# Expert gate and up products with the weights as the stationary side, loaded per item

## The diff under test

Gate and up weights of an item's expert are loaded by SyncE from HBM into one of 16 places (`held`, in tiles that attention no longer uses) on the same semaphore as the item's rows. TensorE uses them as the stationary operand with the transposed rows as the moving one, so gate and up come out with the hidden features on the partitions; the product of silu and up is then already the transposed operand that the down product takes. Two waits and some orders move with it: gate and up now follow two items behind the row transpose, and VectorE makes the hidden product after the index row.

```diff
+        held = [t[:, b // 2, (b % 2) * HALF:(b % 2 + 1) * HALF] for t in (QF, XNT) for b in range(4)]
+        held += [t[:, b // 2, 2 * (b % 2):2 * (b % 2) + 2, :].rearrange("p t c -> p (t c)") for t in (KF, XN) for b in range(4)]
...
+            def load_weights(j, at):
+                sp.dma_start(held[j], w_ffn[:, bass.ds(at[j], 2 * EXP_DIM)]).then_inc(xs[j], 16)
+
             def load(it, at):
+                w = weights(it)
                 for j in range(BODY):
                     if j % 2 == 0:
 
                         sp.wait_ge(s_acc, it * BODY + (j + 2 - BODY))
                     sp.dma_start(XS[:, j, :], routed[bass.ds(at[j], P), :]).then_inc(xs[j], 16)
+                    load_weights(j, w)
...
+            sp.wait_ge(t_table, 2)
+            w = weights(0)
+            sp.wait_ge(b_num, NQ)
+            sp.wait_ge(a_q, NQ)
+            for j in range(8):
+                load_weights(j, w)
...
-            for j in range(FIRST, BODY):
+            for j in range(FIRST, 8):
                 sp.dma_start(XS[:, j, :], routed[bass.ds(at[j], P), :]).then_inc(xs[j], 16)
+            for j in range(8, BODY):
+                sp.dma_start(XS[:, j, :], routed[bass.ds(at[j], P), :]).then_inc(xs[j], 16)
+                load_weights(j, w)
...
-            def item_t(n, j, rows=True, hid=True):
-                a, b = (0 if rows else 1), (2 if hid else 1)
-                act.wait_ge(s_T, n + 1)
-                nc.scalar.copy(xhT[:, j % 2, a:b, :], pXH[j % 2][:, a:b, :]).then_inc(s_xhT, 1)
+            def item_t(n, j):
+
+                nc.scalar.copy(xT[:, j % 4, :], pXG[j % 2][:, 0, :]).then_inc(s_xT, 1)
...
             def hidden(n, j):
+                dve.wait_ge(s_up, n + 1)
                 dve.wait_ge(s_silu, n + 1)
-                nc.vector.tensor_tensor(h[:, j % 2, :], pGU[j % 2][:, EXP_DIM:2 * EXP_DIM], sg[:, j % 2, :],
+                nc.vector.tensor_tensor(h[:, j % 4, :], pU[j % 2], sg[:, j % 2, :],
                                         ALU.mult).then_inc(s_h, 1)
...
-                if hid:
-                    pe.wait_ge(s_h, n - 2)
-                    i = nc.tensor.transpose(pXH[j % 2][:, 1, :], h[:, (j - 3) % 2, :], ident)
-                i.then_inc(s_T, 1)
-
-            def gate_up(n, j, w):
-
-                pe.wait_ge(s_xhT, n + 1)
-                nc.tensor.matmul(pGU[j % 2][:, 0:2 * EXP_DIM], xhT[:, j % 2, 0, :],
-                                 WF[:, bass.ds(w, 2 * EXP_DIM)], start=True, stop=True).then_inc(s_gu, 1)
...
+            def transpose(n, it, j):
+                pe.wait_ge(xs[j], it * 32 + 32)
+                return nc.tensor.transpose(pXG[j % 2][:, 0, :], XS[:, j, 0:D], ident)
+
+            def gate(n, j):
+
+                return nc.tensor.matmul(pXG[j % 2][:, 1, :], held[j][:, 0:EXP_DIM], xT[:, j % 4, :],
+                                        start=True, stop=True)
+
+            def up(n, j):
+
+                nc.tensor.matmul(pU[j % 2], held[j][:, EXP_DIM:], xT[:, j % 4, :],
+                                 start=True, stop=True).then_inc(s_up, 1)
+
+            def down(n, j, w):
+
                 wait(pe, s_y, n - 1)
-                nc.tensor.matmul(pY[j % 2], xhT[:, (j + 3) % 2, 1, :], WF[:, 2 * EXP_DIM:][:, bass.ds(w, D)],
+                nc.tensor.matmul(pY[j % 2], h[:, j % 4, :], WF[:, 2 * EXP_DIM:][:, bass.ds(w, D)],
                                  start=True, stop=True).then_inc(s_D, 1)
...
-                    transposes(n, it, j, hid=not (first and j < 3))
-                    if not (first and j < 1):
-                        gate_up(n - 1, (j - 1) % BODY, w[j + 3])
+                    if not (first and j < 4):
+                        pe.wait_ge(s_h, n - 3)
+                    if not (first and j < 2):
+                        pe.wait_ge(s_xT, n - 1)
+                    i = transpose(n, it, j)
+                    if not (first and j < 2):
+                        i = gate(n - 2, (j - 2) % BODY)
+                    i.then_inc(s_TG, 1)
+                    if not (first and j < 2):
+                        up(n - 2, (j - 2) % BODY)
```

More of the change, by code:

```diff
@@ L185, in preln_block @@
         Y = sb("Y", [P, (BLOCKS + 1) * YROW])
-        xhT = attT[:, :].rearrange("p (b a c) -> p b a c", b=2, a=2)
-        sg, h = att[:, 0:2, :], att[:, 2:4, :]
+        xT = attT[:, :].rearrange("p (b c) -> p b c", b=4)
+        sg, h = att[:, 0:2, :], V[:, 0, :, 0:D]
+        held = [t[:, b // 2, (b % 2) * HALF:(b % 2 + 1) * HALF] for t in (QF, XNT) for b in range(4)]
+        held += [t[:, b // 2, 2 * (b % 2):2 * (b % 2) + 2, :].rearrange("p t c -> p (t c)") for t in (KF, XN) for b in range(4)]
         sh_s = [rq[:, :], rk[:, :, :].rearrange("p t c -> p (t c)")]
@@ L204, in preln_block @@
         pR = pZ[:, 128:128 + QUAD * EXPERTS].rearrange("p (t e) -> p t e", e=EXPERTS)
-        pXH = [pT[:, 0:2 * P].rearrange("p (a c) -> p a c", a=2), pN[:, 2, :].rearrange("p (a c) -> p a c", a=2)]
-        pGU = [pQ, pZ]
+        pXG = [pT[:, 0:2 * P].rearrange("p (a c) -> p a c", a=2), pN[:, 2, :].rearrange("p (a c) -> p a c", a=2)]
+        pU = [pQ[:, 0:P], pZ[:, 0:P]]
         pY = [pKVN[:, 0, 0:D], pN[:, 0, 0:D]]
@@ L270, in preln_block @@
         ysc = [sem(f"ysc{j}") for j in range(4)]
-        s_T, s_xhT, s_gu, s_silu, s_h = sem("s_T"), sem("s_xhT"), sem("s_gu"), sem("s_silu"), sem("s_h")
+        s_TG, s_xT, s_up, s_silu, s_h = sem("s_TG"), sem("s_xT"), sem("s_up"), sem("s_silu"), sem("s_h")
         s_D, s_y, s_acc = sem("s_D"), sem("s_y"), sem("s_acc")
@@ L336, in rows, with weights @@
                 return values(sp, table[0:1, T_ROW, bass.ds(it * BODY, BODY)], EXPERTS * REGION)
+            def weights(it):
+                return values(sp, table[0:1, T_EXP, bass.ds(it * BODY + WLEAD, BODY)], (EXPERTS - 1) * F_EXP)
+            def load_weights(j, at):
+                sp.dma_start(held[j], w_ffn[:, bass.ds(at[j], 2 * EXP_DIM)]).then_inc(xs[j], 16)
             def load(it, at):
+                w = weights(it)
                 for j in range(BODY):
@@ L347, in _ @@
                                                             max_val=2)[1]
+            sp.wait_ge(t_table, 2)
[4 more added lines that the diff above has]
+                load_weights(j, w)
+            at = values(sp, table[0:1, T_ROW, 0:FIRST], EXPERTS * REGION)
             sp.wait_ge(scat[0], 16 * QUAD * TOP_K * NQ // 2)
             sp.wait_ge(scat[1], 16 * QUAD * TOP_K * (NQ // 2 - 1))
-            sp.wait_ge(t_table, 2)
-            at = values(sp, table[0:1, T_ROW, 0:FIRST], EXPERTS * REGION)
             for j in range(FIRST):
@@ L492, in _ @@
                 step(s)
-            def item_t(n, j, rows=True, hid=True):
-                a, b = (0 if rows else 1), (2 if hid else 1)
-                act.wait_ge(s_T, n + 1)
-                nc.scalar.copy(xhT[:, j % 2, a:b, :], pXH[j % 2][:, a:b, :]).then_inc(s_xhT, 1)
+            def item_t(n, j):
+                nc.scalar.copy(xT[:, j % 4, :], pXG[j % 2][:, 0, :]).then_inc(s_xT, 1)
             def silu(n, j):
-                act.wait_ge(s_gu, n + 1)
-                nc.scalar.activation(sg[:, j % 2, :], pGU[j % 2][:, 0:EXP_DIM], ACT.Silu).then_inc(s_silu, 1)
+                nc.scalar.activation(sg[:, j % 2, :], pXG[j % 2][:, 1, :], ACT.Silu).then_inc(s_silu, 1)
             def shared(i):
@@ L521, in body @@
                     n = it * BODY + j
-                    item_t(n, j, hid=not (first and j < 3))
-                    if not (first and j < 1):
-                        silu(n - 1, (j - 1) % BODY)
+                    act.wait_ge(s_TG, n + 1)
+                    if not (first and j < 2):
+                        silu(n - 2, (j - 2) % BODY)
+                    item_t(n, j)
                     if not first and j == 3:
@@ L533, in _ @@
                 body(it, False)
[L534 to L537, removed]
+            for k in range(2):
+                act.wait_ge(s_TG, ITEMS + k + 1)
+                silu(ITEMS - 2 + k, BODY - 2 + k)
             for i in range(AFTER, HALVES):
@@ L927, in body @@
                         gather(n - YLEAD, (j - YLEAD) % BODY, y[j])
+                        gather_row(n - YLEAD, (j - YLEAD) % BODY, y[j])
                     if not (first and j < 2):
                         hidden(n - 2, (j - 2) % BODY)
-                    if not (first and j < YLEAD):
-                        gather_row(n - YLEAD, (j - YLEAD) % BODY, y[j])
                     if not first and j == 8:
@@ L950, in _ @@
                 gather(ITEMS - YLEAD + k, BODY - YLEAD + k, y[k])
+                gather_row(ITEMS - YLEAD + k, BODY - YLEAD + k, y[k])
                 if k < 2:
                     hidden(ITEMS - 2 + k, BODY - 2 + k)
-                gather_row(ITEMS - YLEAD + k, BODY - YLEAD + k, y[k])
             def total(q):
@@ L1174, in _ @@
                 step(s)
[L1178 to L1183, removed]
-                if hid:
-                    pe.wait_ge(s_h, n - 2)
```

(32 more changed lines are left out.)

## The program it belongs to

```python
logits = jnp.einsum('btc,ec->bte', x, router_w)
top_vals, top_idx = jax.lax.top_k(logits, TOP_K)      # TOP_K = 2 of 16
gates = jax.nn.sigmoid(top_vals)
...
gu = jnp.einsum('nc,ech->neh', xf, gate_up_w)         # c = 128, h = 256
gate, up = jnp.split(gu, 2, axis=-1)
h = jax.nn.silu(gate) * up
out_all = jnp.einsum('neh,ehc->nec', h, down_w)
moe = jnp.einsum('ne,nec->nc', w_full, out_all).reshape(Bb, Tt, C)
...
return moe + shared
```

## The kernel as it stood

| what | value |
| --- | --- |
| median of 3 runs (lowest to highest) | 240.6 us (240.03 to 241.1) |
| the profiled execution's own time | 238.49 us |
| its span | 236.7 us |
| granted TensorE clock over the span, share of full speed | 0.988 |
| PE busy | 211.3 us (89%) |
| PEld busy | 171.4 us (72%) |
| DVE busy | 162.4 us (69%) |
| ACT busy | 128.1 us (54%) |
| POOL busy | 123.1 us (52%) |
| DMA | 33.07 MB, mean 140 GB/s |

### Profiler output for the unedited kernel

One profiled execution on the slowest core, in us unless ns is written; L12 is line 12 of the kernel. 1 busy time (PEld: TensorE's weight loads), 2 busy tenths in 40 slices (PEclk: granted clock), 3 DMA queues, 4 the chain that ended last, 5 costly groups with the idle time before them and its releaser, 6 DMA issues.

```text
span 236.7 us, 5413 instructions
## 1 busy us (share of the span) xinstructions
PE 211.3 (89%) x1334; PEld 171.4 (72%) x1335; DVE 162.4 (69%) x759; ACT 128.1 (54%) x341; POOL 123.1 (52%) x132
## 2 busy tenths in 40 slices
PE   5989999999999989989969999989999989989910
PEld 1556777777768767458949888978979979969810
DVE  4696899989889867367436756556546646652796
ACT  2768897798794551532227665555556546532200
POOL 0000004777777777777704666747657757773000
PEclk9999999999999999999999999999999999999995
DMA  6999997211111111139325544434434433112997
GB/s 222 395 435 144 173 368 236 83 52 56 53 52 56 53 55 56 53 95 174 96 64 133 138 111 114 110 88 111 112 78 118 123 89 83 51 58 58 374 390 276
DMA packets 26843, 33.07 MB, mean 140 GB/s; under 512 B 4531, under 2 KB 21046, under 8 KB 26694
## 3 DMA queue, kind: packets, MB, share of 16 engines
q1 hardware_dynamic: 18934, 21.16, 31.3%
q0 software_dynamic: 4096, 8.46, 11.1%
q10 hardware_dynamic: 3792, 3.21, 4.9%
HBM read 15.74 MB, written 12.75 MB: 120 GB/s over the span
## 4 chain that ended last, share of the span: by engine, by line
PE 35%; issue 5%; DMA 4%; DVE 4%; POOL 1%; POOLq 1%; DVEq 0%; SPq 0%
PE pZ L1192 8%; PE pQ L1192 7%; PE pN L1200 4%; PE pKVN L1200 4%; PE pKVN L1207 3%; PE pT L1183 2%; PE pT L1186 2%; PE pN L1186 2%; PE pN L1183 2%; DVE X L961 2%; DMA ZB<-results 2%; PE pKV L1212 2%; DMA routed<-ZB,ROWS 1%; DMA results<-Y 1%; DMA XS<-routed 1%
## 5 line engine op out<-in xcount | busy, mean ns | idle before, releaser
L383 POOL DMA_INDIRECT routed<-ZB,ROWS x64 | 61.6, 963 | 56.8 <-DVE ROWS L711 38.2
L400 POOL DMA_INDIRECT results<-Y x64 | 61.3, 958 | 35.7 <-DVE Y L843 21.3
L838 DVE SCALAR_TENSOR_TENSOR Y<-pKVN,XS,Y 128x128 f32 x40 | 14.0, 350 | 20.1 <-PE pKVN L1200 19.6
L498 ACT COPY attT<-pT 128x256 f32<-128x256 f32 (+1 forms) x42 | 15.2, 363 | 21.4 <-PE pT L1186 16.5
L1192 PE MATMUL pZ<-WF,attT 128*128 x80 | 25.7, 403 | 0.0
L1192 PE MATMUL pQ<-WF,attT 128*128 x80 | 24.7, 390 | 0.3 <-ACT attT L498 0.3
L838 DVE SCALAR_TENSOR_TENSOR Y<-pN,XS,Y 128x128 f32 x40 | 14.0, 351 | 14.7 <-PE pN L1200 14.3
L498 ACT COPY attT<-pN 128x256 f32<-128x256 f32 (+1 forms) x41 | 15.1, 367 | 10.5 <-PE pN L1186 10.2
L1200 PEld LDWEIGHTS pN<-WF,attT 128*128 128x128 f32 x80 | 15.0, 190 | 2.4 <-issue 0.4
L1200 PEld LDWEIGHTS pKVN<-WF,attT 128*128 128x128 f32 x80 | 15.1, 190 | 2.1
L1200 PE MATMUL pN<-WF,attT 128*128 x80 | 15.6, 276 | 0.2 <-issue 0.2
(11 more groups left out here) (192 smaller groups left out, 513.3 us busy)
## 6 DMA issues: line engine op xcount, KB each, us to landing
XS<-routed SPq DMA_DIRECT2D x80, 65.0 KB, 1.9
Y<-pad SPq DMA_DIRECT2D x1, 4160.0 KB, 25.4
WF<-w_ffn SPq DMA_DIRECT2D x1, 3456.0 KB, 14.3
ZB<-results SPq DMA_DIRECT2D x6, 512.0 KB, 6.0
X<-x SPq DMA_DIRECT2D x8, 256.0 KB, 5.1
routed<-pad SPq DMA_DIRECT2D x25, 65.0 KB, 13.0
out<-X ACTq DMA_DIRECT2D x6, 256.0 KB, 4.9
routed<-ZB,ROWS POOLq DMA_INDIRECT x64, 2.3
```

What stands on the lines that cost most here:

```text
L383: nc.gpsimd.indirect_dma_start(routed, bass.IndirectOffsetOnAxis(ap=ROWS[:, q, t, k:k + 1], axis=0), Z[:, q, t, k, :], None).then_inc(scat ...
L400: nc.gpsimd.indirect_dma_start(results, bass.IndirectOffsetOnAxis(ap=Y[:, b * YROW + D:b * YROW + D + 1].bitcast(U32), axis=0), Y[:, b * Y ...
L498: nc.scalar.copy(xhT[:, j % 2, a:b, :], pXH[j % 2][:, a:b, :]).then_inc(s_xhT, 1)
L838: nc.vector.scalar_tensor_tensor(part, pY[j % 2], XS[:, j, D + 1:D + 2], part, ALU.mult, ALU.add).then_inc(s_y, 1)
```

## Forecast, written ahead of the run

Two close limits were seen in the item stage, TensorE's step per item and GpSimd's scatters. Eighty items give 8 us, also GpSimd's ceiling, less 2 us for turn-boundary waits and a slower start: 240.6 - 6 = 234.6 us, range 231.5 to 239.5.

## Timing with the edit

New time over old: 1.0434, so slower.

The changed kernel took 250.24 us (median of 10 runs, 249.03 to 251.69) against 239.94 us (10 runs): ratio 1.0434, 95% interval 1.0399 to 1.0468. It is slower by 10.3 us where 6 us of gain were forecast.

What follows compares the result with a forecast made beforehand.

Steps and rivals of the forecast that it cites:

- TensorE's step per item falls from 0.88 to 0.78 us: Item stage, TensorE: seven 128-column weight-load and matmul pairs at 0.111 us save 0.10 us per item, 8 us over eighty items.
- No new wait at ScalarE and VectorE: Item stage: ScalarE and VectorE get shorter or equal operations with two steps of slack, so no new wait was expected.
- GpSimd's scatters limit the gain to 6 us: Item stage: 64 scatters at 1.264 us end at 207.8 against 215.8, ceiling 8 us; 2 us off leaves 6 us.
- The weight loads raise the DMA share to about 0.85: Item stage, DMA engines: 80 x 128 packets at 62.6 ns add 40 us over 85 us to a share of 0.38.
- issued some nine items ahead: Item stage: weight loads go out about nine items before use, so the high DMA share was called bearable; no size given.
- A slower start: Start of the item stage: 1 MB of weights loads among token scatters; 2 us taken off, together with turn-boundary waits.
- The strongest way to the slower side: Item stage: at 110 ns per weight packet, transfers need 105 us against a 92 us stage, about 253 us; slower 0.13.

## Afterwards

### Why the prediction was wrong

The main cause of the slowdown is the time that one engine, SyncE, needs to issue DMAs. Two loads per item at 0.54 us each, plus the reading of 32 table values, make a turn of 16 items 20.06 us or more on SyncE, while TensorE needed 18.3 us for a turn before the change, and turns of the changed kernel take 16.7 us once SyncE is relieved. With every byte of the weights still loaded, but eight of the 16 weight loads of a turn issued by ScalarE, the kernel took 237.4 us in place of 250.2; with the bytes cut to an eighth and all issues left on SyncE it still took 247.0. The granted clock does not explain the step from 250.2 to 237.4: it was 0.967 and 0.972 over the spans of these two kernels, and 0.77 in both at 120 to 135 us. The eight moved loads took the reading of eight table values with them; what of the 13 us is issue and what reading was not separated, but in a turn on SyncE the 32 issues are 17 us and the reading 2.2.

- *TensorE's step per item falls from 0.88 to 0.78 us, by seven pairs of weight load and matmul at 0.111 us.* Right: it is 0.77 us where neither rows nor weights are late.
- *No new wait at ScalarE and VectorE, and GpSimd's scatters limit the gain to 6 us.* Right for this part of the change: with the weights taken from the resident tile, no loads at all, the kernel took 233.9 us (forecast 234.6), ratio 0.974 (0.9685 to 0.9794). Its 64 scatters start over 81.2 us from first to last, where 80.9 us had been reckoned for all of them.
- *The weight loads raise the DMA share to about 0.85, "high but bearable, as they are issued some nine items ahead".* This step failed. The share was well estimated: 0.85 when half of the loads went over ScalarE, and scatters then kept the pace of the kernel without loads (47.56 against 47.74 us for the last 37). But "issued some nine items ahead" had no reckoning of the engine that issues, and it did not hold: in the changed kernel TensorE already waited for the first weights of the last turn, and began that item 2.2 us after SyncE had issued them, when SyncE was only at the third item's weights. The forecast priced the transfers and put the issues at nothing, the one term larger than all others: 13 us. With it, and with 3 us for the bytes, the sum is 240 - 6 + 13 + 3 = 250. The weight load and the transpose that waited for it, in the timeline of the changed kernel:

```profile
199.69 0.33 SPq L344 DMA_DIRECT2D QF<-w_ffn  x1
...
201.87 0.33 PE L1197 MATMUL pT<-CN,XS 128*128 128x128 f32 x1 [1.50 <-DMA QF<-w_ffn]
```

- *A slower start, because 1 MB of weights is loaded among the token scatters.* Right in kind. The DMA share at 105 to 120 us rose from 0.71 to 1.04, and with the issues spread over two engines the loads still cost 3.5 us against the kernel without any (237.4 and 233.9 us), all of it lost before the 27th scatter; the forecast had set 2 us for this and for the waits at turn boundaries together. How much of the 3.5 us is late rows and how much the slower clock of that stretch (0.77 granted at 120 to 135 us with the loads, 0.89 without) was not separated.
- *The strongest way to the slower side, weight packets that take 110 ns.* It did not come: on the page of the changed kernel the packets of SyncE's queue take 58.7 ns on average (45.0% of 16 engines' 248.3 us over 30454 packets), where 62.6 had been taken. The kernel became slower by another way than the one named.

The price could have been read in the trace of the kernel before. Two rows of SyncE's timeline cover loads that follow each other, 14 in 7.89 us and six in 3.24 us. That is 0.56 and 0.54 us each, with one or two longer issues in either row. At 0.54 us, 32 loads are 17.3 us, and the reading of 32 table values, some 2.2 us by the two groups of 1.1 us in the changed kernel, brings the estimate to 19.5 us, against a turn of 18.3 us:

```profile
120.82 7.89 SPq L359 DMA_DIRECT2D XS<-routed  x14
...
217.19 3.24 SPq L368 DMA_DIRECT2D ZB<-results  x6
```

The Trainium skill, "Perfetto Trace Analysis", sections "What "DMA-bound" means" and "DMA Optimizations", counts an issuing engine whose track is filled with DMA instructions as a bound of its own, apart from the DMA engines, and names balancing the issues over several engines as what may help. The trace agrees: SyncE's issues followed each other without a wait while the DMA engines stood at 0.72, and moving eight of 32 issues a turn to ScalarE took 12.9 us off. The Trainium skill, "DMA: Bandwidth & Descriptors", section "Rules for kernel authors", says that spreading DMAs over engines buys no bandwidth and saves only the issue time. The runs agree: with the loads spread over two engines the kernel still took 3.5 us more than without any, and the issue time that was saved was worth 12.9 us.

### What to carry to other kernels

Price a new DMA twice: its bytes on the DMA engines, and its issue, with the register reads that go with it, on the engine that issues it; then lay the second sum beside the period of the loop. An engine that shows no busy time, as SyncE does on the page's first lines, can still set the pace. When loads come late, ask first whether they were issued late: a cut in bytes and a move of issues to another engine told the two apart here.

### What the runs showed of the hardware

A load of 16 partitions (16 KB) took as long to issue on SyncE as one of 128 partitions (128 KB): mostly 0.33 to 0.34 us in the record and 0.51 to 0.62 us from one load to the next. The time went by the instruction, not by the bytes or the partitions. The reading of 16 table values on SyncE took 1.1 us, in which nothing was issued.

Ten megabytes of weights more, with half of their loads issued by ScalarE, at a DMA share of 0.85 and about 240 GB/s, slowed neither GpSimd's scatters (47.56 us for the last 37, 47.74 without the loads) nor TensorE's steady item (0.78 us from one row transpose to the next in both kernels).

At the start of the item stage the granted TensorE clock was 1.00 over 120 to 135 us before the change and 0.77 after it. Before it, TensorE waited 1.11 us for the third item's rows; in the changed kernel 2.24 us, after which the row transposes took 0.42 us in place of 0.27. From 124 to 128 us the changed kernel was granted 0.50, the lower of the two levels (1.2 GHz), and the kernel before 1.00. The kernel without weight loads waited 2.33 us there and was granted 0.89 over 120 to 135 us, so the length of this wait does not tell the clock by itself.
